# A transformer's second layer, in halves of the tokens, with a delay filter by cosine and sine sums

### Which function is being tuned?

```python
x = x + tanh(g_xattn[0]) * attention0(layernorm(x), ctx)            # first layer: softmax attention
x = x + tanh(g_ffn[0]) * expert_choice_ffn0(x)                      # 8 experts of width 512 and a shared one
# second layer: correlation over delays
q = layernorm(x)
Q, K, V = (proj(y, W, b) for y in (q, ctx, ctx))                    # 16 heads of 8 features
R = irfft(rfft(Q, axis=2) * conj(rfft(K, axis=2)), n=L, axis=2)
mean_value = R.mean(axis=1).mean(axis=1)                            # over heads and positions
w = softmax(mean_value[:, the first 8 delays])
V_agg[t] = sum over d of w[d] * V[(t + d) % L]
x = x + tanh(g_xattn[1]) * (V_agg @ Wo.T + bo)
# second layer: 32 routed experts of width 64, and a shared one
scores = sigmoid(layernorm(x) @ gate.T)
combine = weights of the best 6 experts within the best 4 of 8 groups, scaled
x = x + tanh(g_ffn[1]) * (sum over e of combine[e] * (silu(x @ g_e.T) * (x @ u_e.T)) @ d_e.T + shared)
```

### What does the change do?

The second layer joins the block of the first layer's experts, and nearly all of its steps run for one half at a time. The constants are folded by PE during step 62 of the first layer's experts and prepared by DVE after slot 13. The delay matrix and its trip through DRAM are gone: the projected context is multiplied by two tables of cosines and sines (`wave`), scaled per frequency by sums made from the 8 weights (`transfer`, `sine_part`, `filtered`), and multiplied back by a third table (`aggregate`). Half 0 is routed alone with POOL waiting for it; half 1 is normalised and routed between gates. `EARLY` goes from 9 to 6, `LEAD` from 12 to 17, the ring `RC` from 9 to 7, the ring `RB` of loaded weights from 6 to 4.

```diff
@@ first_ffn, PE and DVE
+                if step == FOLD_AT:
+                    pe.wait_ge(added, TPG * (PLACE[SLOTS + GO - 1] + 1))
+                    fold(pe)
...
-            for n in ORDER:
+            for n in ORDER[:-GO]:
                 if n < SLOTS:
                     add(n)
                 else:
                     merge(n)
+                if n == 13:
+                    prepare(dve)
@@ second_layer
-        EARLY, LEAD = 9, 12
-        RA, RC, RH = LEAD + 3, 9, 3
-        CQ, RB = 2, 6
+        EARLY, LEAD = 6, 17
+        RA, RC, RH = LEAD + 3, 7, 3
+        NEWTON, GATES = 3, 6
+        CQ, RB = 2, 4
@@ SP
-            nc.sync.dma_start(ctxR[:], ins["ctxRT"]).then_inc(side_loaded, 16)
-            nc.sync.dma_start(gw[:], ins["gate1T"]).then_inc(side_loaded, 16)
...
-            nc.sync.dma_start(we_dram, WE[:]).then_inc(we_stored, 16)
-            sp.wait_ge(we_stored, 16)
-            for j in range(GO):
-                nc.sync.dma_start(CM[0:64, TPG * j:TPG * j + TPG, 0:64], toeplitz(j, 0)).then_inc(loaded[j], 16)
...
+            store(0)
+            sp.wait_ge(c_stored, 16)
             for m in range(NC * GO):
                 b, j = m // NC, m % NC
+                if m == RB + 1:
+                    store(1)
+                if m == NC:
+                    sp.wait_ge(c_stored, 32)
@@ PE
+            def wave(g):
+                pe.wait_ge(cv_out, g + 1)
+                need(pe, waves_out, 2 * g)
+                for k, name in enumerate(("wave1", "wave2")):
+                    nc.tensor.matmul(WAVES[k], V[name][:], C["cv"][:, g].rearrange(all_tiles), start=True,
+                                     stop=True).then_inc(waves, 1)
...
+            def aggregate(g):
                 for t in range(TPG):
-                    last = nc.tensor.matmul(BAG[j][:, 128 * t:128 * t + 128], CM[:, TPG * j + t, :],
-                                            cv[:, TPG * j + t, :], start=True, stop=True)
+                    pe.wait_ge(y_made, TPG * g + t + 1)
+                    last = nc.tensor.matmul(BAG[g][:, 128 * t:128 * t + 128], V["back"][:], YW[:, g, t, :],
+                                            start=True, stop=True)
...
-            fold()
-            sums()
-            multiply()
-            project_ctx()
+            sums(0)
+            multiply(0)
+            for g in range(GO):
+                project_ctx(pe, g)
+            wave(0)
+            spread_weights(0)
+            sums(1)
+            multiply(1)
             aggregate(0)
-            aggregate(1)
+            wave(1)
+            spread_weights(1)
             turn_normed(0)
             route(0)
             up(0)
-            turn_normed(1)
-            up(1)
-            route(1)
-            for n in range(2, LEAD + 2):
-                if n == EARLY:
-                    for j in range(GO):
-                        turn(j)
-                    for j in range(GO):
-                        project(j)
+            aggregate(1)
+            for n in range(1, LEAD + 2):
                 up(n)
-            for n in range(N2):
+                if n == 6:
+                    turn(0)
+                if n == 8:
+                    project(0)
+                    turn_normed(1)
+                if n == 11:
+                    route(1)
+            for n in range(N2 + 1):
                 if n + LEAD + 2 < N2:
                     up(n + LEAD + 2)
-                down(n)
+                if n:
+                    down(n - 1)
+                if n == 2:
+                    turn(1)
+                if n == 5:
+                    project(1)
@@ POOL
             def gate(n):
-                s = n % 2
+                pool.wait_ge(chosen, 1)
                 pool.wait_ge(silu_done, n + 1)
                 pool.wait_ge(u_copied, n + 1)
-                nc.gpsimd.tensor_tensor(au[:, n % RA, :], sg[:, s, :], uc[:, s, :], ALU.mult).then_inc(gated_early, 1)
+                nc.gpsimd.tensor_tensor(au[:, n, :], au[:, n, :], ac[:, n, :], ALU.mult).then_inc(gated_early, 1)
@@ DVE
+            def filtered(g):
+                dve.wait_ge(waves, 2 * g + 2)
+                for t in range(TPG):
+                    dve.wait_ge(halved, TPG * g + t + 1)
+                    nc.vector.scalar_tensor_tensor(out=YW[:, g, t, :], in0=C["wave"][:, g, 0, t], scalar=ab[:, g, 0, t:t + 1],
+                                                   in1=half_y[:, g, t], op0=ALU.mult, op1=ALU.add).then_inc(y_made, 1)
...
-            spread_x2()
-            prepare()
-            nc.vector.memset(CM[:].rearrange(all_tiles), 0.0).then_inc(prepared, 1)
-            delays()
+            add(SLOTS - 2, range(TPG))
+            moments2(0)
+            delays(0)
+            add(SLOTS - 1, range(TPG // 2))
+            softmax(0)
+            add(SLOTS - 1, range(TPG // 2, TPG))
+            moments2(1)
+            transfer(0)
+            filtered(0)
+            delays(1)
+            softmax(1)
             attend(0)
             see(0)
-            moments(0)
+            transfer(1)
+            norm(0)
+            low_x(0)
+            choose(0, 0)
+            filtered(1)
             attend(1)
-            norm(0)
+            gate(EARLY)
             see(1)
-            low_x(0)
-            moments(1)
+            gate(EARLY + 1)
+            root_by_steps(1)
             norm(1)
+            transposed(0)
+            gate(EARLY + 2)
             low_x(1)
-            dve.wait_ge(filled, 6)
-            dve.wait_ge(exped, GO)
-            n = alternate(0, choose_groups)
-            n += alternate(n, choose_experts)
...
-            for n in range(EARLY, LEAD):
+            gate(EARLY + 3)
+            gate(EARLY + 4)
+            choose(1, EARLY + 5)
+            for n in range(EARLY + 5 + GATES, LEAD):
                 gate(n)
             for n in range(N2):
                 if n + LEAD < N2:
                     gate(n + LEAD)
                 low(n)
+                if n == 6:
+                    transposed(1)
```

More of the change, by code:

```diff
@@ L690, in by_expert @@
             return v.rearrange("p (e j) -> p e j", e=E0)
-        block = ctx.enter_context(nc.Block())
+        fold, project_ctx = constants_by_pe(nc, sem, P, W, V, C)
+        prepare = constants_by_vector(nc, sem, P, W, V, C)
+        late = {}
         @block.sync
@@ L1013, in add @@
                     dve.wait_ge(xt_out, b + 1)
-                for k in range(TPG):
-                    if n >= SLOTS - GO and k:
+                for k in parts:
+                    if n >= SLOTS - GO and k != parts[0]:
                         see(n, k - 1)
@@ L1049, in _, with second_tiles @@
                     merge(n)
-def second_layer(nc, sem, P, W, X, XT, XSTATS, V, WFH, WFL, ins, we_dram, c_dram, out):
+                if n == 13:
+                    prepare(dve)
+            late["add"] = add
+    return lambda n, parts: late["add"](n, parts), project_ctx
+def second_tiles(sb):
+    names = {"wq1T": 128, "wk1T": 128, "L1_xattn_Wv": 128, "wo1T": 128, "L1_xattn_bv": 1, "bo1_row": 128,
+             "wave1": 128, "wave2": 128, "back": 128, "turns": 2 * DH, "gate1T": E1,
+             "L1_ffn_e_score_correction_bias": E1, "ctx": TO}
+    V = {n: sb("v_" + n, [128, k], F32) for n, k in names.items()}
+    V |= {n: sb("v_" + n, [NBG, k], F32) for n, k in {"bq1": 128, "bk1": 128, "side": 128, "place": TPG}.items()}
+    C = {n: sb("c_" + n, [128, k], F32) for n, k in {"wq": 128, "wvo": 128, "bvo": 128}.items()}
+    C |= {n: sb("c_" + n, [128, k], F16) for n, k in {"bvo16": 128, "bvo_rows": 128, "gwh": E1, "gwl": E1}.items()}
+    C |= {n: sb("c_" + n, [NBG, GO, k], F32) for n, k in {"ks": 128, "qb": 128, "held": DH}.items()}
+    C["cv"] = sb("c_cv", [128, GO, TPG, D], F32)
+    C["wave"] = sb("c_wave", [128, GO, 2, TPG, D], F32)
+    C["masked"] = sb("c_masked", [128, GO, TPG, NBG], F32)
+    C["seg_g"], C["seg_e"] = sb("seg_g", [128, TPG, NG1], F32), sb("seg_e", [128, TPG, E1], F32)
+    return V, C
@@ new lines, with constants_by_vector, prepare, made @@
+PREPARED = 18
+def constants_by_vector(nc, sem, P, W, V, C):
+    prepared, folded = sem("d_prepared"), sem("d_folded")
+    def prepare(dve):
+        n = [0]
+        def made(instruction):
+            instruction.then_inc(prepared, 1)
+            n[0] += 1
+            return n[0]
+        def after(k):
+            dve.wait_ge(prepared, k)
+        dve.wait_ge(folded, 1)
+        scale = W["gx"][:, 1:2]
+        made(nc.vector.tensor_copy(C["wq"][:], P[:, 6, 0:128]))
+        made(nc.vector.tensor_scalar(C["wvo"][:], P[:, 6, 128:256], scale, None, ALU.mult))
+        at = made(nc.vector.tensor_tensor(C["bvo"][:], P[:, 6, 256:384], V["bo1_row"][:], ALU.add))
+        zero = made(nc.vector.memset(C["bvo_rows"][:], 0.0))
+        after(at)
+        at = made(nc.vector.tensor_scalar(C["bvo"][:], C["bvo"][:], scale, None, ALU.mult))
+        dve.wait_ge(folded, 2)
```

(221 more changed lines are left out.)

428 lines of the change are left out of this document (171 added, 257 removed).

### What does the profiler show before the change?

How to read it: one execution, slowest core, us unless ns; L and a number is a source line. 1 busy time by engine, 2 the same in 40 slices (tenths; PEclk the granted TensorE clock), 3 DMA queues, 4 the chain that set the end, 5 groups by cost and what they waited for, 6 DMA issues and landing times. The chain is left out here.

```text
span 530.9 us, 15274 instructions; the slowest of 8 cores (524.7 to 530.9 us)
## 1 busy us (share of the span) xinstructions
PE 445.9 (84%) x5917; PEld 260.8 (49%) x5917; DVE 379.0 (71%) x867; ACT 338.5 (64%) x627; POOL 342.0 (64%) x367
## 2 busy tenths in 40 slices
PE   1558799989999999898677989999988676889977
PEld 1223455555655555554434667677766532434322
DVE  5824598888988888887757887875334269447896
ACT  3336588877877778775448989999852045245544
POOL 1214588878877777776558988899950017059991
PEclk9866799999999999998968999998896568679988
DMA  4254446565555666432010111110001000399830
GB/s 114 76 153 109 152 156 168 166 172 174 165 151 143 141 181 181 141 101 64 1 39 1 41 42 42 41 53 32 1 1 49 14 1 1 45 136 201 161 122 20
DMA packets 38517, 49.79 MB, mean 94 GB/s; under 512 B 5916, under 2 KB 27341, under 8 KB 38446
## 3 DMA queue, kind: packets, MB, share of 16 engines
q1 hardware_dynamic: 30990, 42.40, 31.1%
q10 hardware_dynamic: 7456, 6.43, 5.0%
HBM read 39.75 MB, written 9.05 MB: 92 GB/s over the span
## 5 line engine op out<-in xcount | busy, mean ns | idle before, releaser
L533 DVE TENSOR_REDUCE mx<-P 128x16 bf16<-128x1024 f32 x64 | 77.6, 1212 | 24.5 <-PE P L268 22.4
L897 POOL TENSOR_TENSOR HL<-HS,HH 128x512 f16<-128x512 f32 x72 | 82.8, 1158 | 13.8 <-ACT HH L847 13.3
L472 POOL TENSOR_TENSOR zh<-ES 128x512 f32<-128x512 f32 x64 | 81.6, 1274 | 11.2 <-ACT ES L407 11.2
L407 ACT ACTIVATE ES<-P 128x1024 f32<-128x1024 f32 x64 | 65.5, 1024 | 10.4 <-PE P L278 10.2
L1413 POOL TENSOR_TENSOR f_ac<-f_au,CB 128x512 f32<-128x512 f32 x32 | 48.0, 1532 | 23.4 <-DMA CB<-c_dram 22.6
L845 ACT ACTIVATE HS<-P,WR 128x512 f32<-128x512 f32 x72 | 50.3, 698 | 9.5 <-PE P L733 8.5
L481 POOL TENSOR_TENSOR VV<-v,rz 128x256 f32<-128x256 f32 x64 | 39.7, 621 | 23.2 <-DVE rz L545 16.5
L460 POOL TENSOR_TENSOR x<-xg,x 128x512 f16<-128x512 f32 x16 | 18.6, 1163 | 55.9 <-ACT x L354 49.9
L756 PE MATMUL P<-WH,HH 128*128 128x128 f16 x288 | 53.5, 223 | 0.0
L756 PE MATMUL P<-WL,HH 128*128 128x128 f16 x288 | 53.4, 223 | 0.0
L756 PE MATMUL P<-WH,HL 128*128 128x128 f16 x288 | 53.4, 223 | 0.0
(11 more groups left out here) (338 smaller groups left out, 1338.0 us busy)
## 6 DMA issues: line engine op xcount, KB each, us to landing
qk_scratch<-qk SPq DMA_DIRECT2D x32, 256.0 KB, 4.2
CB<-c_dram SPq DMA_DIRECT2D x32, 256.0 KB, 11.3
QM<-qk_scratch SPq DMA_DIRECT2D x192, 32.0 KB
KS<-qk_scratch ACTq DMA_DIRECT2D x48, 128.0 KB
WR<-in_experts SPq DMA_DIRECT2D x9, 514.5 KB, 3.8
xg<-in_xT SPq DMA_DIRECT2D x16, 256.0 KB, 4.8
cg<-in_ctxT SPq DMA_DIRECT2D x16, 256.0 KB, 4.9
WR<-in_experts SPq DMA_DIRECT2D x8, 384.0 KB, 4.2
```

Source lines behind the costliest of these rows:

```text
L407: nc.scalar.activation(ES[:, n % ERING], s, ACT.Exp, scale=DH ** -0.5 / WSCALE ** 2).then_inc(exped, 1)
L472: nc.gpsimd.tensor_tensor(zh[:, n % ZRING], e[:, :, 0:L // 2], e[:, :, L // 2:L], ALU.add).then_inc(halved, 1)
L533: nc.vector.tensor_reduce(mx[:, n % 2], S[n % 2].rearrange("p u (h l) -> p (u h) l", l=L), AX.X, ALU.max).then_inc(maxed, 1)
L897: nc.gpsimd.tensor_tensor(HL[:, n % 2, c], HS[:, n % 2, c], HH[:, n % 2, c], ALU.subtract).then_inc(low_done, 1)
```

### What were the times without the change?

| | us |
|---|---|
| median of 3 runs (lowest, highest) | 531.86 (530.46, 544.23) |
| the profiled execution's own time | 532.59 |
| its span (slowest core; cores 524.7 to 530.9) | 530.9 |
| PE busy in the span | 445.9 (84%) |
| DVE busy | 379.0 (71%) |
| ACT busy | 338.5 (64%) |
| POOL busy | 342.0 (64%) |

### Faster or slower?

| | before | changed |
|---|---|---|
| median us (lowest, highest), 14 runs each | 533.12 (530.46, 544.23) | 527.75 (523.23, 542.65) |
| profiled execution's own time, its span | 532.59, 530.9 | 529.91, 528.2 |
| spans of the 8 cores | 524.7 to 530.9 | 517.4 to 528.2 |
| PE / DVE / ACT / POOL busy, us | 445.9 / 379.0 / 338.5 / 342.0 | 435.0 / 393.4 / 344.5 / 335.2 |

What follows compares the result with a forecast made beforehand. Where the change acts, the kernel was taken as bound by order, not by one engine. 15 + 5 - 2 was given as 18 to 25 us, since weights already wait; 22 was taken, so 510 us, between 497 and 521.

Steps and rivals of the forecast that it cites:

- The attention through cosine and sine sums, without the block boundary and the matrix through DRAM: Start of the second layer, first half: about 19 us to the first up product, near 414, 14 us earlier.
- I put that at 29 us, so the down products start near 452 instead of 467: VectorE's second-half attention, stepwise root, eleven gates and second routing before its first low half: 29 us, down products near 452.
- The weights of the first half through DRAM earlier: First half routed alone, chosen near 423, its weights back near 441; before, GpSimd stood still until 466.
- Five up products and five gates out of the last stage, 5 us, and 4 more to reach 22: Last stage loses five up products and five gates: up to 7 us, counted 5; sum 18 to 25, taken 22.
- The terms 15 + 5 - 2: Gains of 15 us from earlier down products and 5 from the last stage, less 2 for folds in the first layer.
- Folds in the first layer, a loss of 2 us: Folds put into the first layer, which TensorE bounds, give back about 2 us.
- The way to the other side: Serial chains at the lower clock, low halves no earlier than 467, smaller weight ring starves GpSimd: 534 us.

### Why was the prediction wrong?

The forecast was 510 us (497 to 521), the measured time 527.75 us against 533.12: a gain of 1.1% in place of 4%. The main cause of that outcome is that the step from the end of the first routing to VectorE's first low half took 39 to 42 us (medians of two profiles) in place of the 29 forecast. The change does start the up products 11 us earlier, but the first down product starts as late as before, 73 to 75 us behind the first layer's last expert product against 72.5. What is left of the gain is the shorter last stage and a first layer that ended 1.5 us earlier in that profile (391.1 against 392.6 us). Of that overrun of 10 to 13 us, some 5 are shown to come from the order of TensorE's and VectorE's queues: with one call moved the first down product came 5.3 us earlier and the kernel was 5 to 8 us faster. Some 5 us more lie in VectorE's chain and are only read from the trace.

- **The attention through cosine and sine sums, without the block boundary and the matrix through DRAM: right.** 19 us were forecast from the last expert product to the first up product, against 33. Measured were 21.4 against 32.4 us; 2 to 3 us of the forecast gain were missing.
- **"I put that at 29 us, so the down products start near 452 instead of 467": the step that failed.** That was the forecast for VectorE's work between the first routing and its first low half: the second half's attention, a stepwise root, eleven gates and the second routing. On the slowest core the first routing ended at 421.0 us, and the first low half began at 464.0, 43 us later. The forecast named only VectorE's own work for these 29 us and put the waits for the other engines at nothing. TensorE's second `aggregate` came right behind the first up product, and its input `filtered(1)` came behind the whole first routing in VectorE's order. So TensorE stood 7.6 us at the head of its queue (0.00 of 5 us busy from 415 to 420), with up products 1 to 16 behind, which belong to the first half and did not need this input, and then VectorE stood 8.5 us waiting for up product 6. With the one call moved behind up product 5, both waits fell below 2 us, the first down product came 5.3 us earlier and the kernel took 521.5 us instead of 526.9. The same move in a kernel with 12 instead of 17 pairs gated ahead (LEAD) gave 520.8 instead of 528.5 us.
- **The rest of that step is VectorE's chain and is only read, not tested.** With the order mended the step still takes 34 us, and the first down product starts 67.5 us behind the last expert product, where the forecast meant 57. Of these 10 us some 5 are this step, 2 to 3 were lost before the first routing ended (30.6 us behind the last expert product, forecast 28), and 2 lie between the first low half and the first down product, for which the forecast had nothing. On the slowest core of that run the step held waits of 2.1 us for the exponentials of the second routing and 4.2 us in all for up products, and four filter operations that took 4.2 us instead of 1.2 beside GpSimd's gates. With these gates held back the four took 1.1 us, but the root and the norm behind them were stretched instead, and the start moved by only 0.7 us; what the contention costs stays open.
- **The weights of the first half through DRAM earlier: half right.** They were forecast 25 us earlier and came 17 us earlier, since `turn(0)`, the transposing of the chosen weights on TensorE, stands behind up product 6, and those products were late (434.0 us, with the choice made at 421.0). With the one call moved they came 23 us earlier. It cost nothing: the first low half was later still.
- **Five up products and five gates out of the last stage, 5 us, and 4 more to reach 22: mis-sized.** The terms 15 + 5 - 2 make 18; the other 4 us were put down to the weights that already wait, without a working. Where the clock was full the stage went from 57.6 us to 53.1 us, 4.5 us for both terms together. With LEAD 12 it was 54.3 to 55.4 us, so 1 to 2 us come from the lead. That the rest comes from the waiting weights is a reading, not tested. The trace shows VectorE as the limit that is left: TensorE waited 11.2 us for low halves from 465 to 515 us on core 2 in the profile at full clock, against 5.7 before. That the five products stand ahead of the first down product instead was no loss: with LEAD 12 the time did not fall (528.5 us).
- **Folds in the first layer, a loss of 2 us: not seen.** The last expert product came at 391.1 us (median of the cores) against 392.6 before. The clock differed (0.92 to 0.96 from 340 to 388 us before, 1.00 in the changed kernel), so the cost of the folds stays open.
- **The way to the other side** (534 us) named VectorE's waits and low halves no earlier than 467, with GpSimd starved by the smaller ring of weights. The first of these is nearly what happened (464 us). The second did not: in the last stage GpSimd of core 2 waited 5.3 us for weights, against 5.1 us before.

In the profile of the slowest core a spell at a granted clock of 0.81 took away what the last stage gained: 57.4 us on the four cores that had it, 53.0 to 53.7 us on the others. That is the reading of one execution. In another profile of the same program no core had it in that stage, and that execution took 525.91 us. The Trainium skill, "TensorE: Matmul & The Clock Gate", Part 1, "Seeing it yourself", names such a third state, 13/16 of the full clock, and has it taken by a whole die when three of its cores run dense matmuls. The level agrees with the 0.81 of this trace. The extent does not, if cores 0 to 3 and 4 to 7 are the dies: cores 0, 1, 4 and 5 had it, while 2, 3, 6 and 7 ran mostly at 1.00, and the measurement decides.

### What carries over to other kernels?

An estimate of a chain that adds up one engine's work is a lower bound. Before using it, go through each in-order queue and ask, for every instruction that waits for another engine, what stands in front of its input there and what stands behind it here that needs nothing. When work is cut in halves so that halves can overlap, the steps of half 1 that sit early in one queue and late in another undo the overlap; moving one call was worth about as much here (5 to 8 us) as the whole rewrite (5.6 us). A first milestone that comes earlier (up products by 11 us, weights by 17 us) says little until the milestone that sets the end has moved.

### What did the runs show of the hardware?

- A VectorE operation on two SBUF tensors, 128x128 float32, took 343 to 346 ns with GpSimd still and up to 1359 ns beside GpSimd's 128x512 products. The Trainium skill, "GPSIMD Engine Reference", section 1, "Specifications", lists GpSimd's SBUF interfaces as shared with VectorE, with contention for operations with two SBUF inputs or in a 2-port perf mode; for two inputs this trace agrees.
- Operations with one SBUF tensor were stretched too: the four of the second norm (128x128 float32) took 4.89 us beside GpSimd's products and 1.12 us without, one of the root (128x4) 1.19 against 0.17 us. In which mode they ran, no row shows. A copy out of PSUM (128x512 float32) kept its 0.68 us both times.
- The granted clock differed between cores in one stage of one execution: 1.00 on four cores and 0.81 on the other four, which cost 4.3 us in 53. The kernel before had its lowered spell in the first layer's experts instead (0.92 to 0.96 on all cores from 340 to 388 us), the changed one ran there at 1.00.
